# Perceiver block: the feed-forward's weights and tokens are split in natural layout and turned by transposing DMA, and the first weight quarter is prepared during the last attention tiles

**Trace summary.** One profiled execution on the slowest core, in us unless ns is written; L12 is line 12 of the kernel. 1 busy time (PEld: TensorE's weight loads), 2 busy tenths in 40 slices (PEclk: granted clock), 3 DMA queues, 4 the chain that ended last, 5 costly groups with the idle time before them and its releaser, 6 DMA issues.

```text
span 1553.5 us, 23648 instructions
## 1 busy us (share of the span) xinstructions
PE 1422.8 (92%) x9968; PEld 829.6 (53%) x9968; DVE 686.5 (44%) x908; ACT 501.6 (32%) x969; POOL 715.3 (46%) x547
## 2 busy tenths in 40 slices
PE   6349999999999999998587889999999999999998
PEld 5136666677666666665543444444444444444443
DVE  2933444444444444423754334554462444444310
ACT  5034555665566555544323311111111111010100
POOL 1002333434444343203775547777775676486500
PEclk9779999999999999999788989999999999999999
DMA  8997666677776766655512120111110111111000
GB/s 308 375 343 285 239 238 238 242 263 272 272 265 253 254 239 238 240 212 192 203 54 109 55 81 28 54 55 54 55 55 7 48 55 55 54 54 55 28 28 27
DMA packets 90841, 240.15 MB, mean 155 GB/s; under 512 B 12400, under 2 KB 12400, under 8 KB 78320
## 3 DMA queue, kind: packets, MB, share of 16 engines
q1 hardware_dynamic: 90736, 238.64, 41.4%
HBM read 205.06 MB, written 33.55 MB: 154 GB/s over the span
## 4 chain that ended last, share of the span: by engine, by line
PE 70%; POOL 11%; DVE 7%; DMA 4%; SPq 3%; ACT 3%; issue 2%; POOLq 0%; ACTq 0%
PE bank L411 20%; PE pv L502 10%; PE pv L503 10%; PE pv L504 10%; PE sums L449 7%; PE pv L480 6%; PE pv L460 5%; POOL prod L984 2%; POOL prod L980 2%; POOL prod L991 2%; SPq L307 1%; DMA arena<-L_attn_Wq 1%; POOL x_buf L1017 1%; POOL x_buf L1022 1%; PE pv L476 1%
## 5 line engine op out<-in xcount | busy, mean ns | idle before, releaser
L502 PE MATMUL pv<-arena,turned 128*128 128x512 f16 x1024 | 392.0, 383 | 6.7 <-DVE arena L807 4.2
L503 PE MATMUL pv<-arena,turned 128*128 128x512 f16 x1024 | 391.9, 383 | 0.0
L504 PE MATMUL pv<-arena,wqkv 128*128 128x512 f16 x1024 | 391.6, 382 | 0.0
L411 PE MATMUL bank<-ident,arena 128*128 128x128 f32 x2240 | 294.0, 283 | 71.2 <-DMA arena<-ctx 46.4
L562 ACT COPY arena<-bank 128x512 f32<-128x512 f32 x512 | 264.1, 613 | 180.7 <-PE bank L411 180.3
L411 PEld LDWEIGHTS bank<-ident,arena 128*128 128x128 f32 x2240 | 243.7, 142 | 137.6 <-DMA arena<-ctx 47.2
L991 POOL TENSOR_TENSOR prod<-prod,qkv 128x1024 f32<-128x1024 f32 x64 | 150.9, 2357 | 301.3 <-DVE den L765 301.3
L765 DVE TENSOR_REDUCE den<-prod 128x16 f32<-128x1024 f32 x64 | 77.9, 1217 | 250.4 <-ACT prod L592 250.4
L980 POOL TENSOR_TENSOR prod<-qkv 128x1024 f32<-128x1024 f32 x64 | 126.6, 1978 | 96.8 <-DVE top L757 96.8
L502 PEld LDWEIGHTS pv<-arena,turned 128*128 128x128 f16 x1024 | 101.0, 99 | 128.2 <-issue 7.1
L504 PEld LDWEIGHTS pv<-arena,wqkv 128*128 128x128 f16 x1024 | 101.0, 99 | 123.3 <-issue 4.3
(11 more groups left out here) (75 smaller groups left out, 1275.8 us busy)
## 6 DMA issues: line engine op xcount, KB each, us to landing
arena<-ctx SPq DMA_DIRECT2D x256, 512.0 KB, 10.8
x_buf<-x SPq DMA_DIRECT2D x16, 1024.0 KB, 4.8
arena<-L_attn_Wq SPq DMA_DIRECT2D x16, 1024.0 KB, 7.5
x_scratch<-x_buf SPq DMA_DIRECT2D x16, 1024.0 KB, 12.5
x_buf<-x_scratch SPq DMA_DIRECT2D x16, 1024.0 KB, 4.7
out<-x_buf SPq DMA_DIRECT2D x16, 1024.0 KB, 3.8
arena<-L_ffn_weight_q SPq DMA_DIRECT2D x12, 1024.0 KB, 6.2
xn<-L_ffn_weight_q SPq DMA_DIRECT2D x2, 1024.0 KB, 5.9
```

The lines of the kernel that those rows point to most:

```text
L411: mm = nc.tensor.transpose(bank[n % NBANK][:, j * P:(j + 1) * P], block_in, ident[:])
L502: nc.tensor.matmul(y, x_high[p][:, c, :], w_high[d][:, c, :], start=(c == 0), stop=False)
L503: nc.tensor.matmul(y, x_low[p][:, c, :], w_high[d][:, c, :], start=False, stop=False)
L504: mm = nc.tensor.matmul(y, x_small[p][:, c, :], w_low[d][:, c, :], start=False, stop=(c == DC - 1))
```

**Starting point.**

| | before |
|---|---|
| median of 3 runs | 1554.64 us |
| the profiled execution, its own time | 1555.3 us |
| its span in the trace | 1553.5 us |
| TensorE busy (matmul) | 1422.8 us, 92% |
| VectorE busy | 686.5 us, 44% |
| ScalarE busy | 501.6 us, 32% |
| GpSimd busy | 715.3 us, 46% |
| mean granted TensorE clock | 0.965 |
| DMA moved | 240.15 MB, mean 155 GB/s |

**Task.**

```python
def _L0_ffn_ref(x, weight_q3, weight_ranges, bias):
    OUT, IN, GROUP = (2048, 2048, 32)
    r = weight_ranges.astype(jnp.float32)
    x_min = r[:, 0:1]
    x_max = r[:, 1:2]
    w = weight_q3.astype(jnp.float32) / 7.0 * (x_max - x_min) + x_min
    w = w.reshape(OUT, IN)
    return jnp.einsum('bsi,oi->bso', x, w) + bias.astype(jnp.float32)

x = x + _L0_xattn_ref(_layernorm(x, axis=-1), ctx_4096)
x = x + _L0_attn_ref(_layernorm(x, axis=-1), Wq, bq, Wk, bk, Wv, bv)
x = x + _L0_ffn_ref(_layernorm(x, axis=-1), weight_q3, weight_ranges, bias)
```

**Patch.** Rows and normalised tokens are now split in their natural layout: a high float16 part (GpSimd for the first four row tiles, ScalarE for the rest), and a low part on VectorE. Both parts are then turned by a transposing DMA issued by SyncE, 128 x 2048 float16 each. TensorE has no transposes of weights or of feed-forward tokens any more. An output block is still 48 matmuls, but high x low goes into a PSUM bank of its own, and VectorE adds the two banks in two instructions. All row tiles are scaled by VectorE, and the integer conversion by ScalarE is gone; the group ranges are worked out for one row tile at a time. Row tiles 0 to 3 share one buffer, and are loaded, scaled and split during the last two attention tiles; the rest rotate over four. The instructions of every engine are reordered to match.

```diff
+ROW_SLOT = (0, 0, 0, 0, 1, 2, 0, 1, 2, 0, 1, 2, 0, 3, 0, 3)
+EARLY_ROWS = 4
...
-        row_home = ([arena[:, SLOTS * SLOT + n * D:SLOTS * SLOT + (n + 1) * D] for n in range(4)]
-                    + [xn[:], wqkv[:, D:2 * D]])
-        step_of = prod[:, 0:OT * G].rearrange("p (t g) -> p t g", g=G)
-        least_of = prod[:, OT * G:2 * OT * G].rearrange("p (t g) -> p t g", g=G)
+        row_home = [x_buf[:, 1, :], arena[:, SLOTS * SLOT:SLOTS * SLOT + D],
+                    arena[:, SLOTS * SLOT + 2 * D:SLOTS * SLOT + 3 * D], xn[:]]
+
+        def natural(space):
+            parts = space.bitcast(F16)
+            return parts[:, 0:D], parts[:, D:2 * D]
+
+        row_parts = [natural(prod[:]), natural(arena[:, SLOTS * SLOT + D:SLOTS * SLOT + 2 * D]),
+                     natural(arena[:, SLOTS * SLOT + 3 * D:SLOTS * SLOT + 4 * D]), natural(wqkv[:, 0:D])]
+        token_parts = [row_parts[2], row_parts[3]]
+        step_of = [top[:, 0], top[:, 1]]
+        least_of = [den[:], num[:]]
...
+        y_high = [pv[(k + 1) % 4] for k in range(4)]
+        y_low = [sums, bank[0], bank[1], bank[2]]
...
             def load_rows(t):
-                if 4 <= t < 12:
-                    sp.wait_ge(bank_full, TURN["rows", t - 4, 3] + 1)
+                s = ROW_SLOT[t]
+                if t == 0:
+                    sp.wait_ge(x1_stored[1], 16 * ((NT - 3) // 3 + 1))
+                    sp.wait_ge(xn2_ready, NT - 2)
+                elif row_use(t) > 1:
+                    wait_rows_split(sp, max(n for n in range(t) if ROW_SLOT[n] == s))
+                elif s == 3:
+                    wait_tokens_split(sp, 1)
+                else:
+                    sp.wait_ge(pair_scored, PAIRS * NT)
+                sp.dma_start(row_home[s].bitcast(I32), q_rows[t]).then_inc(rows_loaded[s], 16)
+
+            def turn_rows(t):
+                d, s = t // TPB, ROW_SLOT[t]
+                part = slice((t % TPB) * P, (t % TPB + 1) * P)
+                if t == 0:
+                    sp.wait_ge(pv_filled, 4 * (NT - 1))
+                elif t == 4:
+                    sp.wait_ge(pv_filled, 4 * NT)
                 elif t == 12:
-                    sp.wait_ge(bank_full, TURN["xn3", 1, 3] + 1)
-                elif t >= 14:
-                    sp.wait_ge(bank_full, TURN["rows", t - 2, 3] + 1)
-                sp.dma_start(row_home[row_slot(t)].bitcast(I32), q_rows[t]).then_inc(rows_loaded[row_slot(t)], 16)
+                    wait_rows_turned(sp, 10)
+                    wait_rows_turned(sp, 11)
+                wait_rows_split(sp, t)
+                high, low = row_parts[s]
+                sp.dma_start_transpose(w_high[d][:, :, part], high).then_inc(w_turned[s], 16)
+                sp.dma_start_transpose(w_low[d][:, :, part], low).then_inc(w_turned[s], 16)
+
+            def turn_tokens(i):
+                if i == 1:
+                    sp.wait_ge(qkv_done, NT)
+                elif i >= 2:
+                    sp.wait_ge(y_filled, products_until(i - 2))
+                wait_tokens_split(sp, i)
+                high, low = token_parts[min(i, 1)]
+                sp.dma_start_transpose(x_high[i % 2], high).then_inc(x_turned[i % 2], 16)
+                sp.dma_start_transpose(x_low[i % 2], low).then_inc(x_turned[i % 2], 16)
...
+                if t == 1:
+                    sp.dma_start(rng_of, ranges).then_inc(rng_loaded, 16)
+                if t == NT - 2:
+                    load_rows(0)
+                    load_rows(1)
+            turn_rows(0)
             load_x1(0)
-            sp.wait_ge(pair_scored, PAIRS * NT)
-            for t in range(4):
-                load_rows(t)
-            sp.wait_ge(pv_filled, 4 * NT)
+            turn_rows(1)
+            load_rows(2)
+            turn_rows(2)
+            load_rows(3)
+            load_rows(4)
+            load_rows(5)
+            turn_tokens(0)
+            turn_rows(3)
+            load_rows(6)
+            turn_rows(4)
+            load_rows(7)
             sp.dma_start(bias_row, bias.unsqueeze(0).broadcast_to((P, D))).then_inc(bias_loaded, 16)
             store_x1(NT - 1)
+            turn_rows(5)
+            load_rows(8)
             load_x1(1)
-            load_x1(2)
-            for t in range(4, OT):
-                load_rows(t)
-            store_out(0, 2 * DB - 1)
+            turn_rows(6)
+            load_rows(9)
+            turn_rows(7)
+            load_rows(10)
+            turn_tokens(1)
+            for t in range(8, OT):
+                turn_rows(t)
+                if t in (8, 9, 10):
+                    load_rows(t + 3)
+                elif t in (12, 13):
+                    load_rows(t + 2)
+                elif t == 14:
+                    load_x1(2)
+            turn_tokens(2)
+            store_out(0)
             load_x1(3)
-            store_out(1, 2 * DB)
+            store_out(1)
             for i in range(2, NT):
                 if i + 2 < NT:
                     load_x1(i + 2)
-                store_out(i, (i + 1) * DB)
+                if i + 1 < NT:
+                    turn_tokens(i + 1)
...
-            def product(p, d, bank_of, filled, halfway=()):
-                if filled >= DB:
-                    pe.wait_ge(y_emptied, filled - (DB - 1))
+            def product(p, d, k):
+                if k >= 4:
+                    pe.wait_ge(y_emptied, k - 3)
+                high, low = y_high[k % 4][:], y_low[k % 4][:]
                 for c in range(DC):
-                    if c == DC // 2:
-                        for t in halfway:
-                            turn_rows(t)
-                    y = pv[bank_of][:]
-                    nc.tensor.matmul(y, x_high[p][:, c, :], w_high[d][:, c, :], start=(c == 0), stop=False)
-                    nc.tensor.matmul(y, x_low[p][:, c, :], w_high[d][:, c, :], start=False, stop=False)
-                    mm = nc.tensor.matmul(y, x_small[p][:, c, :], w_low[d][:, c, :], start=False,
+                    nc.tensor.matmul(high, x_high[p][:, c, :], w_high[d][:, c, :], start=(c == 0), stop=False)
+                    nc.tensor.matmul(low, x_high[p][:, c, :], w_low[d][:, c, :], start=(c == 0), stop=(c == DC - 1))
+                    mm = nc.tensor.matmul(high, x_low[p][:, c, :], w_high[d][:, c, :], start=False,
                                           stop=(c == DC - 1))
                 mm.then_inc(y_filled, 1)
...
-            turn_rows(0)
-            turn_rows(1)
+            wait_block(0)
+            wait_tokens_turned(pe, 0)
+            pe.wait_ge(x1_ready, 4 * NT - 2)
+            product(0, 0, 0)
             turn_xn2(NT - 1)
-            turn_rows(2)
             project(NT - 1)
-            turn_rows(3)
-            turn_xn3(0)
+            wait_tokens_turned(pe, 1)
+            product(1, 0, 1)
             pe.wait_ge(qkv_read, NT)
-            for d in range(DB):
-                pe.wait_ge(bank_split, EMPTIED[TURN["rows", TPB * (d + 1) - 1, 3]])
+            for d in range(1, DB):
+                wait_block(d)
                 for p in range(2):
-                    pe.wait_ge(small_ready, p + 1)
-                    product(p, d, (2 * d + p) % DB, 2 * d + p, halfway=rows_beside(d, p)[0])
-                    if p == 0 and d in (0, DB - 1):
-                        turn_xn3(1 if d == 0 else 2)
-                    for t in rows_beside(d, p)[1]:
-                        turn_rows(t)
+                    product(p, d, 2 * d + p)
             for i in range(2, NT):
-                pe.wait_ge(small_ready, i + 1)
+                wait_tokens_turned(pe, i)
                 for d in range(DB):
-                    if d == 2 and i + 1 < NT:
-                        turn_xn3(i + 1)
-                    product(i % 2, d, d, i * DB + d)
+                    product(i % 2, d, i * DB + d)
...
+                nc.scalar.copy(token_parts[min(i, 1)][0], xn[:]).then_inc(x_high_made, 1)
 
             def rows_high(t):
...
+                act.wait_ge(w_ready, t + 1)
+                row_parts_free(act, t)
+                nc.scalar.activation(row_parts[ROW_SLOT[t]][0], row_home[ROW_SLOT[t]], ACT.Copy,
+                                     scale=1.0 / LO).then_inc(w_high_made, 1)
...
+            def prepare_rows(t):
+                find_ranges(t)
+                scale_rows(t)
 
             def rows_low(t):
...
+                high, low = row_parts[ROW_SLOT[t]]
+                if t < EARLY_ROWS:
+                    dve.wait_ge(early_high_made, t + 1)
+                else:
+                    dve.wait_ge(w_high_made, t + 1 - EARLY_ROWS)
+                nc.vector.scalar_tensor_tensor(low, high, -LO, row_home[ROW_SLOT[t]], ALU.mult,
+                                               ALU.add).then_inc(w_low_made, 1)
...
             def token_low(i):
-                for u in range(4):
-                    n = TURN["xn3", i, u]
-                    dve.wait_ge(high_ready, highs(("xn3", i, u)))
-                    high = x_high[i % 2][:, 4 * u:4 * u + 4, :].rearrange("p c n -> p (c n)")
```

(190 more changed lines are left out.)

150 lines of the change are left out of this document (48 added, 102 removed).

**Forecast.** Joint weight preparation was taken to set the time before the third token tile, TensorE later. +44 us before it and -22 us behind it gave +22 us: 1577 us, range 1524 to 1660.

**Outcome.** The kernel now needs 2.5% more time.

The kernel after takes 1593.44 us (median of 4 runs, 1592.04 to 1595.58), the one before 1554.36 us beside it: a ratio of 1.0248, 95% interval 1.0228 to 1.0269. The change costs about 39 us. The profiled execution of the kernel after took 1593.47 us, its span is 1591.7 us.

A forecast was written before the change was run, and what follows sets the result against it.

The forecast's parts named there:

- +44 us up to the third token tile: Weight preparation before the third token tile: that tile starts near 974 us instead of about 930, +44 us.
- -22 us behind it: Later tiles on TensorE: 13 tiles without 16 transposes (about 2.0 us) give back about 26 us, perhaps 22.
- Attention ends 40 us later because VectorE prepares rows ahead of the minimum of the scores: Last two attention tiles: VectorE scales and splits rows before the minimum of the scores, so attention ends some 40 us later.
- The two holes: Waits behind finished scores in the last two attention tiles, while VectorE prepares rows: about 20 us each.
- First product near 785 us: First feed-forward product on TensorE, behind the end of attention: starts near 785 us, no earlier than the 778.1 us before.
- 12 row tiles at 14 us each by the DMA's time: Row tiles left after the first product: load about 5 us, two transposing DMAs at 4.5 us each; 12 x 14 = 168 us.
- The steady tiles give back 22 us: 13 later tiles, 2.0 us of transposes each: about 26 us, perhaps 22, since four-slice self-attention tiles partly wait for GpSimd.

**Why the prediction was right, and where its reasons were not.**

The forecast was slower, 1577 us with a range of 1524 to 1660; measured were 1593.4 us. Its sum was +44 us up to the third token tile and -22 us behind it; measured are +58 us up to the store of tokens 1 and -20 us behind it. The direction and its broad reason, that the joint preparation of weights and tokens loses more than the missing transposes give back, hold. That the two numbers lie only 16 us apart is partly luck: the first product was forecast 20.6 us too early and the twelve row tiles behind it 11.6 us too long.

**The main cause.** The time is lost in the preparation of the weight rows. Each row tile is now loaded, scaled, shifted and split in one place before its buffer can take the next one, where the kernel before loaded up to four tiles ahead and split them out of PSUM. The load of the next tile thereby entered the chain: in the first four tiles, which share one buffer, a tile takes about 25 us, 9 us of them from the end of the split to the landed next tile. With the 12 loads into used buffers left out, so that these tiles hold no real weights, and every other step kept, the kernel took 1546.9 instead of 1593.4 us, less than the 1554.4 us of before; the gain is made half in the first four tiles and half in the other twelve. Three buffers instead of one for the first row tiles, tried on a kernel without row preparation beside attention, gave 19.2 us (1613.9 to 1594.7 us). What of the gain belongs to the waiting, to SyncE's issuing of the two turns ahead of each load (28.5 us in the chain that ended last, against 39.9 us for the loads) and to the traffic was not separated. Nor was GpSimd's share tested: it makes the first four high parts in 5.4 us each, where ScalarE takes 1.9 us for the later ones.

**Attention ends 40 us later because VectorE prepares rows ahead of the minimum of the scores: the mechanism is there, its size and its price were wrong.** Attention ended 63 us later. The two holes were forecast at about 20 us each and measured 20.4 and 41.6 us. But with the minimum first in both tiles attention ended 58 us earlier and the kernel only 14.5 us (1578.9 us): TensorE then waited 44 us for the first weights instead. The forecast set the first product behind the end of attention. In the kernel as it is the product does come there, 4.8 us later, but this hides that it also hangs on the row chain (the first four row tiles, prepared one behind the other and turned), which ends at nearly the same time. The step that failed is this one. With no row prepared beside attention at all the kernel took 1613.9 us, so the early start buys 20 us even with the holes.

**First product near 785 us: too early.** It was 805.6 us. The second hole is nearly the whole difference. It was forecast at about 20 us like the first, but VectorE works through row tile 2 in it (26.2 us from the low part of tile 1 to that of tile 2) and then waits 8.9 us more for the load of tile 3 before it may turn to the scores. In the 26.2 us the high part on GpSimd takes 5.4 us, the normalisation of tokens 0 stands between, and the load stands behind two turns in SyncE's queue.

**12 row tiles at 14 us each by the DMA's time: near in size, wrong in reason.** The forecast was 168 us from the first product to the last turned weights; it was 156.4 us. From the low part of tile 3 to that of tile 15 it is 947.9 - 794.3 = 153.6 us, 12.8 us for each tile. A transposing DMA took 4.0 to 4.5 us, as the estimate of 4.5 us had it. But its landing is not in the chain, except behind the last row tile; what is in the chain is SyncE's time for issuing two turns, some 4 us for a tile, and the load behind them. The turning itself costs nothing beside other copies: with plain copies of the same bytes in place of the 32 turns, which leave the weights unturned, the time was the same, 1593.9 us, though this leaves open what two DMAs of any kind ahead of a load cost. VectorE's work on the ranges does not set the pace either: without the ranges of 14 row tiles the kernel took 1593.3 us, and the time saved came back as waits for loads. The Trainium skill, in Advanced Engine Details and Errata, section X-Bar Transpose (TRN2), says that transposing DMAs on TRN2 are as fast as regular ones; this case agrees (4.0 to 4.5 us against 5.9 to 7.0 us for plain copies of the same bytes in pieces of 256 bytes).

**The steady tiles give back 22 us: right in sum.** Tiles 6 to 15 gained 27 us, 2.7 us for each (2.0 us of transposes were forecast), and tiles 2 to 5 lost 7 us. The forecast took 4 us off its 26 us for these four, and they are 48.6 us each against 46.8 us. The pace in both kernels is that of the slices, which pass between GpSimd, ScalarE and VectorE; VectorE now adds two banks for each block and makes the low part of a token tile in one instruction of 5.4 us between two slices. In one such tile (1083.6 to 1132.1 us, against 1023.1 to 1069.3 us before) GpSimd waits 12.5 us for VectorE, where it waited 10.2 us: 2.3 us, as much as that tile got longer (48.6 against 46.3 us). No run tested it. The next token tile is turned late as well: TensorE waits for it three times, at 1113.8, 1162.6 and 1211.2 us, 13.6 us in all.

**What to carry to other kernels.**

Work taken off the busiest engine helps only where that engine sets the pace; in the weight block it was already waiting, and the new path behind it was longer. Before in-place preparation is moved into a ring of buffers, add up the whole stay of a tile in its buffer, from the issue of the load (and what stands ahead of it in the queue) to the last reader, and divide by the number of buffers: tiles cannot follow each other faster than that. They can be slower: with three buffers for the first row tiles here they still took 17.7 us each, since the engines' own steps stayed. And a hole in an engine's timeline has the price of the time that its removal gives back, not its length: 58 us of attention recovered here were worth 14.5 us, about as much as the row chain moved.

**What the runs showed of the hardware.**

A tiny VectorE instruction can last as long as the GpSimd instruction beside it. In the kernel after, VectorE's subtraction of 64 range values takes 0.16 to 0.22 us or 3.66 us. One of the long ones, in VectorE's timeline, with the low part ahead of it:

```profile
869.65 2.28 DVE L861 SCALAR_TENSOR_TENSOR arena<-arena 128x2048 f16<-128x2048 f16 x1
871.85 3.66 DVE L834 TENSOR_TENSOR top<-wqkv 128x64 f32<-128x64 f16 x1
```

and GpSimd's:

```profile
869.88 5.55 POOL L1057 TENSOR_TENSOR x_buf<-x_buf,num 128x2048 f32<-128x2048 f32 x1 [7.18 <-DVE x_buf L846]
```

GpSimd's shift, alone 3.64 us, lasts 5.55 us, the longer by most of the VectorE instruction that started before it; VectorE's next one ends at 875.5 us, when GpSimd's does (875.4 us). The Trainium skill describes this in SBUF — State Buffer, section "SBUF: two separate sides": VectorE, with two SBUF inputs or in a two-port mode, and GpSimd take a shared pair of ports as an exclusive lock for a whole instruction, and the loser blocks. The trace agrees. VectorE's longer subtractions cost the kernel nothing here: without those of 14 row tiles it took 1593.3 instead of 1593.4 us. GpSimd's shifts beside VectorE's low parts still lasted 5.55 us in that run, so what they cost was not tested.
